# The gate multiply of a selective-scan layer, moved from VectorE to GpSimd

## The diff under test

The gate multiply is recorded on GpSimd's instruction stream in place of VectorE's. The split behind it stays on VectorE.

```diff
@@ em_yfin
         for j in range(NJ):
-            kb.emit(dve, lambda e, j=j, base2=base2, colsS=colsS: e.tensor_mul(
+            kb.emit(pool, lambda e, j=j, base2=base2, colsS=colsS: e.tensor_mul(
                 y_t[j][:, 0:colsS], y_t[j][:, 0:colsS],
                 sz_buf[j][:, base2:base2 + colsS]),
                 reads=(t_sz[j], t_y[j]), writes=(t_y[j],))
             split_cols(lambda j=j, colsS=colsS: y_t[j][:, 0:colsS],
                        ybh[j][:, 0:colsS], ybl[j][:, 0:colsS],
                        (t_y[j],), t_ybh[j], t_ybl[j])
```

## The computation

```python
x, z = jnp.split(x_in @ W_in, 2, axis=-1)
x = _silu(conv(x) + conv_b)
Bm, Cm = jnp.split(x @ W_x, 2, axis=-1)
delta = softplus(x @ W_dt + b_dt)
# scan: h = exp(delta*A)*h + delta*B*u ; y = sum over the states of h*C
y = _selective_scan(x, delta, Bm, Cm, A)
y = y + x * D[None, None, :]
y = y * _silu(z)             # the gate multiply
out = y @ W_out
s = out + residual
return x0 + s * g            # x0 is the layer's input
```

## The kernel as it stood

| | |
|---|---|
| time, median of 2 runs | 13872.67 us (13864.41 to 13880.94) |
| profiled execution: time, and span of its slowest core (core 6) | 13880.01 us, 13878.5 us |
| spans of the 8 cores | 13775.3 to 13878.5 us |
| VectorE (DVE) busy | 9468.4 us, 68% |
| TensorE (PE) busy | 6090.2 us, 44% |
| GpSimd (POOL) busy | 4398.4 us, 32% |
| ScalarE (ACT) busy | 3668.9 us, 26% |
| the multiply L991 on DVE | 256 instructions, median 419 ns |

### Its profile

The page is one execution under the profiler, slowest core; times in us unless marked ns, Lnnn a source line. Parts: engine busy times, 40 slices in busy tenths (PEclk is TensorE's granted clock), DMA queues, the critical chain, the costliest instruction groups (busy, mean ns, idle before and its releaser), DMA issues.

```text
span 13878.5 us, 161985 instructions; the slowest of 8 cores (13775.3 to 13878.5 us)
## 1 busy us (share of the span) xinstructions
PE 6090.2 (44%) x24756; PEld 2638.2 (19%) x24948; DVE 9468.4 (68%) x16965; ACT 3668.9 (26%) x7711; POOL 4398.4 (32%) x6422
## 2 busy tenths in 40 slices
PE   0002535545453635455353644545463645544344
PEld 0001212212121212122221212212121212212222
DVE  0112787777777777777667777777787777777676
ACT  0110323232232323222222323223232323232231
POOL 0111333333332423333232333333242323333233
PEclk9999867777776867677676867777786767777776
DMA  4332212222121212122121212212131212222111
GB/s 104 89 91 71 72 35 70 61 56 62 55 74 48 79 45 74 50 66 64 46 67 30 82 50 61 64 55 64 51 83 37 81 46 68 62 57 63 46 55 48
DMA packets 857708, 861.74 MB, mean 62 GB/s; under 512 B 126049, under 2 KB 814434, under 8 KB 856418
## 3 DMA queue, kind: packets, MB, share of 16 engines
q1 hardware_dynamic: 834594, 790.51, 20.9%
q0 software_dynamic: 22080, 60.84, 1.6%
HBM read 789.05 MB, written 77.59 MB: 62 GB/s over the span
## 4 chain that ended last, share of the span: by engine, by line
DVE 30%; DMA 22%; issue 16%; PE 15%; ACT 8%; POOL 5%; SPq 2%; DVEq 1%; another core or an unknown queue 1%; POOLq 0%; ACTq 0%
DVE h_rg L968 8%; PE ps L479 7%; DVE cmm L979 6%; DMA wbl<-win_l 6%; DMA wbl<-wdt_l 4%; PE ps L484 4%; DVE yy L984 3%; DVE cacc L762 3%; ACT aa L952 2%; DVE bb L961 2%; POOL yy L984 2%; POOL cmm L979 2%; DMA wdt_h<-ybf 1%; DMA brw<-bc_sb 1%; DMA win_h<-ybf 1%
## 5 line engine op out<-in xcount | busy, mean ns | idle before, releaser
L979 POOL TENSOR_TENSOR cmm<-h_rg,bcr 128x256 f32<-128x256 f32 (+2 forms) x2048 | 1565.4, 764 | 6302.8 <-ACT aa L952 3555.9
L968 DVE TENSOR_TENSOR_SCAN h_rg<-aa,carries,bb 128x256 f32<-128x256 f32 (+2 forms) x4096 | 3114.3, 824 | 413.4 <-ACT aa L952 309.6
L952 ACT ACTIVATE aa<-dl,acol_sb 128x256 f32<-128x256 f32 (+2 forms) x4096 | 1912.8, 504 | 1615.7 <-DVE h_rg L968 1464.2
L479 PE MATMUL ps<-xfhl,wbh 128*128 128x512 bf16 (+1 forms) x3584 | 1439.8, 427 | 1226.1 <-DVE dl L527 893.3
L479 PE MATMUL ps<-xihl,wbh 128*128 128x512 bf16 x3904 | 1668.3, 449 | 675.4 <-DMA wbh<-win_h 296.3
L984 POOL TENSOR_TENSOR yy<-yy,cmm 128x256 f32<-128x256 f32 (+2 forms) x2048 | 1688.4, 824 | 298.8 <-POOL cmm L979 7.8
L979 DVE TENSOR_TENSOR cmm<-h_rg,bcr 128x256 f32<-128x256 f32 (+2 forms) x2048 | 1675.7, 818 | 108.4 <-DVE yy L984 2.3
L961 DVE TENSOR_TENSOR bb<-wvv,bcr 128x256 f32<-128x256 f32 (+2 forms) x4096 | 1523.3, 435 | 81.0 <-ACT bcr L907 67.6
L484 PE MATMUL ps<-xihl,wbl 128*128 128x256 bf16 x4096 | 1275.7, 311 | 397.2 <-DMA wbl<-win_l 343.4
L984 DVE TENSOR_TENSOR yy<-yy,cmm 128x256 f32<-128x256 f32 (+2 forms) x2048 | 1166.7, 570 | 218.7 <-DVE cmm L979 6.9
L907 ACT COPY bcr<-ps 128x512 f32<-128x512 f32 (+1 forms) x448 | 258.9, 584 | 3794.0 <-POOL carries L940 2258.1
(11 more groups left out here) (132 smaller groups left out, 7837.0 us busy)
## 6 DMA issues: line engine op xcount, KB each, us to landing
wbh<-win_h SPq DMA_DIRECT2D x1024, 128.0 KB, 2.5
wbl<-win_l SPq DMA_DIRECT2D x1024, 128.0 KB, 2.8
wbh<-wdt_h SPq DMA_DIRECT2D x1024, 128.0 KB, 2.4
wbl<-wdt_l SPq DMA_DIRECT2D x1024, 128.0 KB, 2.6
wbh<-wout_h SPq DMA_DIRECT2D x512, 128.0 KB, 2.2
wbl<-wout_l SPq DMA_DIRECT2D x512, 128.0 KB, 2.2
wbh<-wtT_scr SPq DMA_DIRECT2D x256, 128.0 KB, 2.2
x_tm<-w_in SPq DMA_DIRECT2D x64, 256.0 KB, 3.1
```

The costliest lines, as they stand in the source:

```text
L479: return e.matmul(pacc(gi)[0:rows, 0:2 * colsS], whi_ap, rhs, start=first, stop=False, skip_group_check=True)
L952: kb.emit(act, lambda e, j=j, s=s, ai=ai, colsS=colsS: e.activation(a_t[ai][:, 0:colsS], delta[j][:, 0:colsS], AF.Exp, bias=0.0, scale=aco ...
L968: e.tensor_tensor_scan(hslot(j)[:, 0:colsS], a_t[ai][:, 0:colsS], b_t[ai][:, 0:colsS], carries.ap()[:, cidx:cidx + 1], ALU.mult, ALU.add),
L979: e.tensor_mul(cm_t[ci][:, 0:colsS], hslot(j)[:, 0:colsS], bcrep[sb_i][:, coff:coff + colsS]),
```

## Measured

Change in run time: -0.25%.

| | before | after |
|---|---|---|
| time, median | 13870.33 us (30 runs, 13846.48 to 13899.14) | 13835.73 us (31 runs, 13811.28 to 13862.84) |
| ratio | | 0.9975, 95% interval 0.9969 to 0.998 |
| VectorE busy, slowest core (core 6 before, core 0 after) | 9468.4 us | 9464.2 us |
| TensorE's waits ended by the evacuation L527 of `delta`, row L479 of the page, same cores | 893.3 us | 856.8 us |
| TensorE's wait for the evacuation behind the split, summed over the 15 places between steps, median of the 8 cores | 1002.6 us | 976.7 us |

A forecast was written before the change was run, and what follows sets the result against it. VectorE's gate and split, 21.4 us at each step's end while TensorE waits, was taken as the bound. Shortened to 17 to 18 us, it saves 4 us at 15 places, 60 us: 13812 us, range 13755 to 13872 us.

The forecast's parts named there:

- What bounds the place: At each step's end VectorE's gate and split, 21.4 us, set the pace; whatever shortens them shortens the step, at 15 places.
- What held back most of the gain: At each step's end VectorE and GpSimd disturb each other: beside GpSimd a VectorE instruction of 0.42 us took 0.76 us.
- The size: Over the 15 step ends, 60 us saved in all, giving 13812 us.
- I take 4 us saved, 15 times: At each step's end the stretch falls from 21.4 to 17 to 18 us; 4 us taken as saved, 60 us in all.
- Two terms that cancelled: At each step's end: GpSimd's pitch near 0.85 us; VectorE's tile 1.2 to 1.3 us beside it, ten or eleven tiles done.
- The way to a longer time: At step ends both engines' instructions wholly exclude each other: 1.65 us a tile, 26.4 us, adding 5 us at 15 places, 13950 us.

## Afterwards

### Why the prediction was right, and where its sum was off

The measured 13835.73 us lie in the predicted range of 13755 to 13872 us, which took in any gain from 1 to 118 us. In what follows, the experiments are compared with the kernel before as it was run beside them, 13898.75 us; beside the change it took 13870.33 us.

**What bounds the place: right.** The prediction said that between two steps VectorE's gate and split stand ahead of the evacuation for which TensorE waits, so that time saved there is time saved. TensorE's wait for that evacuation, summed over the 15 places and taken as the median of the 8 cores, moves with the measured time:

| kernel | TensorE's wait at the 15 places | change of it | change of the time, with its interval |
|---|---|---|---|
| before | 1002.6 us | | |
| multiply moved to GpSimd | 976.7 us | -26 us | -34.6 us (-43 to -28) |
| moved, result not awaited | 993.3 us | -9 us | -14 us (-31 to +3) |
| moved, and the cast on ScalarE | 905.9 us | -97 us | -89 us (-117 to -63) |
| multiply left out | 875.2 us | -127 us | -113 us (-133 to -92) |

(The last column is one minus the ratio of each kernel to the one before, times that one's median. The waits are of one execution each.)

**What held back most of the gain: right, and this is the main cause of the outcome.** Without the multiply the time falls by 113 us; moved to GpSimd it falls by 34.6 us. Most of the difference goes to VectorE's own cast and subtraction, the two instructions that split a gated tile, which GpSimd slows while it multiplies: at 256 columns a tile of both takes 0.73 us alone and 1.59 us beside GpSimd's multiplies. It is not a wait for the products: with GpSimd multiplying into a scratch tile that nobody waits for, the cast still took 0.81 us in place of 0.29, and the kernel gained only 14 us (interval -3 to 31). The two engines go in step, one VectorE instruction for one GpSimd instruction: VectorE's two instructions of a tile took 1.42, 1.59 and 1.73 us where GpSimd's pitch, the time from one multiply's start to the next, was 0.70, 0.79 and 0.87 us. With the cast moved to ScalarE, VectorE had one instruction a tile and kept up with GpSimd at 0.86 us a tile, although each tile then passed through three engines; that kernel took 13806.82 us beside 13898.75 us for before, 89 us less.

The Trainium skill, "SBUF — State Buffer", section "Who interferes with whom", says that VectorE and GpSimd share a pair of ports, which one instruction holds until it ends while the other engine fully blocks, that a VectorE instruction with two SBUF inputs meets GpSimd's reads there, and that a cast can do so when it runs in a mode that uses both ports. By that rule the subtraction should be held up while GpSimd multiplies, and the cast can be; the traces agree for the subtraction (0.42 to 0.76 us) and for the cast (0.29 to 0.81 us). That the two then alternate one for one is what the runs here show; that the ports are what holds them up was not tested by itself.

**The size: off by a factor of 1.7.** The forecast gain was 60 us, the measured one 34.6 us (28 to 43). The step that failed is "I take 4 us saved, 15 times". The 4 us were read at the first step's end and are right there: from the start of the last scan to the evacuation 3.9 us were gained. But that step works on 254 columns, and only one more of the 15 places does. At the other 13 the gain is 1.1 to 1.8 us, for two reasons. The tile before cost 1.28 us on average at the second step's end, not 1.33, so only 20.5 us and not 21.4 were there to be shortened. And GpSimd's multiply came every 0.79 us in place of 0.70, and with it both of VectorE's instructions grew, so that the first cast to the evacuation took 18.85 us there and not 17.14. That slower pitch comes from where the gate tile is read, as single runs with all eight cores alike show: with the same 256 columns read from column 2, as the short steps do, 16 multiplies took 11.36 us in place of 12.74, while 254 columns read from column 0 took 12.68 us.

**Two terms that cancelled, by luck.** The prediction had GpSimd at 0.85 us a tile and VectorE at 1.2 to 1.3 us beside it, with ten or eleven tiles done by then; at that place they were 0.70 us, 1.42 us and eight tiles. The sum, 17 to 18 us, came out at 17.14 us all the same. A term was missing, too: GpSimd starts before VectorE's last addition of the scan window, which then takes 0.82 to 0.90 us in place of 0.42. It costs 0.4 to 0.5 us at each place, 7 us over the 15.

**The way to a longer time** (the instructions of both engines wholly excluding each other, 1.65 us a tile over all 16 tiles) nearly came true in its tile time, 1.59 us, but not in its count: GpSimd is through with its 16 while VectorE has done about eight tiles, and the other eight go at 0.73 us.

**What stays open.** The 15 places add up to 26.0 us in the traces of one execution each, 2 us short of the near end of the interval and 9 us short of its middle. The scan windows in between came out 11 us shorter after the change and 20 us longer with the multiply left out (sums of the medians of the 8 cores), in one execution each, while the cores of one execution differ by up to 86 us in that sum; nothing was run to tell whether a part of that is due to the change. The cast on ScalarE with the multiply left on VectorE was not tried either, so these runs don't say how much of the 89 us the multiply on GpSimd adds. Nor was it tried why the column from which the gate tile is read changes GpSimd's pitch.

### What to carry to other kernels

Work handed from VectorE to GpSimd at a place where VectorE goes on with SBUF-to-SBUF work can be paid for twice: count VectorE's instructions beside GpSimd's, not their durations, for each took one GpSimd pitch here. Such a cost shows as longer instructions and not as waits: with 107 us of work taken away, VectorE's busy time fell by 4 us. Ask first whether ScalarE is idle; it took the cast in 0.41 us a tile beside both other engines, while a few tenths of a microsecond in hand-overs were hidden. And before a saving is multiplied by the number of steps, read it at a step of the common shape: the first step is often not one.

### What the runs showed of the hardware that was not expected

GpSimd's two-input fp32 multiply depends on where its operands lie: 16 of them over 256 columns took 12.74 us with both inputs read from column 0 and 11.36 us with the second one read from column 2 (8 bytes on), VectorE's cast and subtraction running beside both. Writing the product to a third tile in place of over its input took it to 13.74 us. With one VectorE instruction a tile in place of two, GpSimd's 16 took 13.68 us, longer and not shorter than beside two: beside the two-input subtraction alone each multiply came 0.86 us after the one before it, beside cast and subtraction 0.73 and 0.86 us in turn. VectorE's cast grew by more than its subtraction (0.29 to 0.81 us against 0.42 to 0.76), so that what a VectorE instruction takes beside GpSimd had little to do with what it takes alone.
